# EdgeConv with a segment maximum: the search samples' masks moved ahead of the clears, computed by rounding and in two halves, and one register for the bound of the scatters

## The chip, the core and the metric

The kernel runs on one core of one Trainium2 chip. The metric is the device time of one execution in microseconds, the median of several runs.

## What is computed

One layer of a graph network over N = 12500 nodes with 64 channels and E = 400000 edges, which are sorted by their destination `dst`:

```python
h = maximum(layernorm(x), 0)
feat = concatenate([h[dst], h[src] - h[dst]], axis=-1)
m = maximum(feat @ W1 + b1, 0) @ W2 + b2
out = segment_max(m, dst)          # 0 for a node without edges
return x + out
```

The first product splits: with W1 in an upper half U and a lower half V, `feat @ W1` is `h[dst] @ (U - V) + h[src] @ V`. So the kernel makes two tables with a row for each node, a = h(U - V) + b1 and b = hV, and each edge needs a[dst] + b[src].

## The kernel before

**Stages.** The edges lie in 128 lanes of 3125 consecutive edges, one lane for each partition. In the main loop a chunk is 12 edges of every lane (260 chunks, and a tail of 5 edges). For each chunk GpSimd (POOL) gathers the rows b[src] with one indirect DMA for each edge column (L382), 11 or 12 for a chunk and 2868 in all, into a ring of 18 slots. The rows a[dst] come otherwise: an array `a_edges` in HBM is filled with zeros by 51 large stores that SyncE (SP) issues (L323, each waits for the one four before it), then each node's row of a is scattered by POOL to the place of the node's first edge (L405, 100 indirect DMAs), and a fill along each lane on VectorE (DVE, L887) spreads it over the node's edges. TensorE (PE) turns and multiplies, ScalarE (ACT) applies the relu, DVE keeps a running maximum (L915), and the states go to HBM. At the end POOL gathers each node's last state (L438, 100 indirect DMAs), DVE adds b2 and x, and SP stores the result.

**The search ahead of it.** The scatter needs the first edge of each node. `dst` is cut into 2500 blocks of 160 edges, and the first `dst` of each block is a sample. The 2500 samples stand in 125 partitions of 20 columns (NP = 125, SCOLS = 20); nodes are numbered 100 to a partition (NJ = 100), and 101 boundaries (SEARCHES) are sought for each of the 125 rows. DVE makes three masks over 20 columns: `above` and `inside` (125 wide: is the sample's node row below this row, is it this row) and `column` (101 wide: is the sample's place in its row below this boundary). PE counts with 40 matmuls (L618, L619, one of `above` and one of `inside` with `column` for each sample column) into one PSUM tile. DVE turns the count to a block number (L770, L771, `blk_idx`), and that releases POOL's first search DMA.

Where a sample's node row comes from is what the change touches: before, L758 compares the sample with all 125 row bases (`base` = rank times 100), L759 sums the answers, L760 makes the row number of the sum, L761 the place in the row.

**After the search starts.** POOL issues 101 search DMAs (L390), one after the other, each fetching one block of 160 for each of 125 rows into a ring of 28 buffers: from the 29th on, a search waits until ACT has counted the block 28 before it (L456, `blk_used`). ACT's counts are written out between its other work: `evacuate(g)` for 25 groups of four node columns, three counts after each. A group needs DVE's a rows (L825), which need the reciprocal of the deviation (L803) and PE's products (L641). DVE's order ahead of that is fixed by hand: clears, masks, block numbers, five times a mean, a subtraction and a variance (`centre`, `variance`: L782 to L788), the weights (L799, L801), the reciprocal, the a rows.

When the searches are issued POOL waits for the b table's stores, gathers the first 14 chunks, waits for `scatter_ready` and for the zero stores (`zeros_stored`), scatters, gathers four more chunks, and from there follows the ring of 18.

**Order on DVE at the start**, L734 to L767: clear the diagonal of W2 (frees POOL's loads of W2), clear `zero_rows` (L735, frees SP's zero stores), small clears (L736 to L739), clear the 32 spare partitions of `a_rows` (L740), the two pages `page` (L741), the diagonal of W1 (L742), three small ones, then the ranks (L748, L749), then the wait for the samples' load (1562.5 KB, SP's first two DMAs, L302) and the masks. `a_rows` holds the masks too: they are a view of its first bytes. `page` shares its bytes with the a rows' buffer and is first loaded by ACT (L519, waits for `page_left`). A `link` around an instruction makes DVE wait for that instruction's own end before the next.

**The bound of the scatters.** An indirect DMA with `bounds_check=E - 1` leaves out rows whose index is larger (nodes without edges). The number is put in a register ahead of each of these DMAs.

```python
for j in range(a, min(b, SEARCHES)):
    if j >= BLK_RING:
        pool.wait_ge(blk_used, j - BLK_RING + 1)
```

Of the kernel before, what the change touches and what calls it, by code (L numbers as in the profile page):

```python
# [9 lines left out]
ALU = mybir.AluOpType  # L10
ACT = mybir.ActivationFunctionType
AX_X = mybir.AxisListType.X

FLT_MAX = 3.4028234663852886e38
EPS = 1e-5
P = 128


def edge_conv(nc, x, src, dst, W1, b1, W2, b2, out):
# [11 lines left out]
    NP = 125  # L31
# [6 lines left out]
    SAMPLES = E // BLOCK  # L38
    SCOLS = SAMPLES // NP
    assert SCOLS * NP == SAMPLES  # L40
    BLK_RING = 28
# [46 lines left out]
    with ExitStack() as ctx:  # L88
# [49 lines left out]
        rank = sb("rank", [P, P + 1])  # L138
        base = sb("base", [P, P])

# [214 lines left out]
        def _(pool):  # L355
# [44 lines left out]
            for s in range(ZQ):  # L400
                pool.wait_ge(zeros_stored[s], 16 * ZEROS // ZQ)

            def scatter_a(a, b):
                for j in range(a, b):
                    nc.gpsimd.indirect_dma_start(  # L405
                        out=a_edges, out_offset=at(first_idx, j), in_=a_rows[:, j, :], in_offset=None,
                        bounds_check=E - 1, oob_is_err=False).then_inc(a_scattered, 16)

# [28 lines left out]
            for j in range(NJ):  # L437
                nc.gpsimd.indirect_dma_start(  # L438
                    out=a_rows[:, j, :], out_offset=None, in_=states, in_offset=at(last_idx, j),
                    bounds_check=E - 1, oob_is_err=False).then_inc(maxima[j // BATCH], 16)  # L440

# [171 lines left out]
        def _(pe):  # L613


            pe.wait_ge(samples_marked, 1)
            for m in range(SCOLS):
                nc.tensor.matmul(ps_s[0:NP, 0:SEARCHES], above[0:NP, m, 0:NP], ones_b[0:NP, :], start=m == 0, stop=False)  # L618
                last = nc.tensor.matmul(ps_s[0:NP, 0:SEARCHES], inside[0:NP, m, 0:NP], column[0:NP, m, :],  # L619
                                        start=False, stop=m == SCOLS - 1)  # L620
# [104 lines left out]
        def _(dve):  # L725
# [9 lines left out]
            nc.vector.memset(zero_rows, 0.0).then_inc(zero_row_set, 1)  # L735
            nc.vector.memset(eps[:, :], EPS)  # L736
            nc.vector.memset(blk_idx[:, :], 0)
            nc.vector.memset(first_idx[:, :], int(OUT_OF_RANGE))
            nc.vector.memset(last_idx[:, :], int(OUT_OF_RANGE))  # L739
            nc.vector.memset(a_rows[SPARE:, :, :], 0.0)  # L740
            nc.vector.memset(page[:, :, :], 0.0).then_inc(page_left, 1)  # L741
            link(nc.vector.memset(w1_diag[:, :, :, :], 0.0))  # L742
            nc.vector.memset(ones_b[:, :], 1.0)
            nc.vector.memset(dst_all[0:1, 0:1], -1)
            nc.vector.memset(ones_h[:, :], 1.0)

            dve.wait_ge(pool_ranks, 2)
            link(nc.vector.tensor_copy(rank[:, :], rank_i[:, :]))  # L748
            link(nc.vector.tensor_scalar(base[:, :], rank[:, 0:P], float(NJ), None, ALU.mult))  # L749
            dve.wait_ge(samples_loaded, 32)  # L750
            link(nc.vector.tensor_copy(smp[0:NP, 0, :], smp_i[0:NP, :]))
            def nodes(values, n):
                return values[0:NP, 0:n].rearrange("p (o n) -> p o n", o=1).to_broadcast((NP, SCOLS, n))

            def samples(k, n):
                return smp[0:NP, k, :].rearrange("p (m o) -> p m o", o=1).to_broadcast((NP, SCOLS, n))

            link(nc.vector.tensor_tensor(above[0:NP, :, 0:NP], nodes(base, NP), samples(0, NP), ALU.is_gt))  # L758
            link(nc.vector.tensor_reduce(smp[0:NP, 1, :], above[0:NP, :, 0:NP], AX_X, ALU.add))  # L759
            link(nc.vector.tensor_scalar(smp[0:NP, 2, :], smp[0:NP, 1, :], -1.0, float(NP - 1), ALU.mult, ALU.add))  # L760
            link(nc.vector.scalar_tensor_tensor(smp[0:NP, 3, :], smp[0:NP, 2, :], -float(NJ), smp[0:NP, 0, :],  # L761
                                                ALU.mult, ALU.add))
            nc.vector.tensor_tensor(inside[0:NP, :, 0:NP], nodes(rank, NP), samples(2, NP), ALU.is_equal)
            nc.vector.tensor_tensor(column[0:NP, :, :], nodes(rank, SEARCHES), samples(3, SEARCHES),
                                    ALU.is_gt).then_inc(samples_marked, 1)
            dve.wait_ge(pool_const, 3)
# [3 lines left out]
            link(nc.vector.tensor_scalar(blk[0:NP, :], ps_s[0:NP, 0:SEARCHES], -1.0, 0.0, ALU.add, ALU.max))  # L770
            nc.vector.tensor_copy(blk_idx[0:NP, :], blk[0:NP, :]).then_inc(blk_ready, 1)  # L771

            def piece(q):
# [23 lines left out]
            for h in range(2):  # L797
                half = slice(h * C, (h + 1) * C)
                nc.vector.tensor_tensor(w1_diag[half, h, 0, :], w1_raw[half, 0, :], w1_raw[half, 1, :],  # L799
                                        ALU.subtract).then_inc(w1_ready, 1)  # L800
                nc.vector.tensor_copy(w1_diag[half, h, 1, :], w1_raw[half, 1, :]).then_inc(w1_ready, 1)  # L801
            dve.wait_ge(sd_ready, PIECES)
            link(nc.vector.reciprocal(stat[0:NP, :, 4, :], stat[0:NP, :, 3, :]))  # L803
# [235 lines left out]
```

## Time and profile before

| | us |
|---|---|
| runs | 4085.41, 4079.10, 4081.74; median 4081.74 |
| the profiled execution: its time | 4073.29 |
| its span | 4071.5 |
| POOL busy, of the span | 3053.3 (75%) |
| PE busy | 2888.8 (71%) |
| DVE busy | 2410.9 (59%) |
| ACT busy | 850.4 (21%) |

The profile is one execution with times from the start of its span; 1.8 us of the execution's time lie outside the span. Busy time leaves out instructions that only move a register, branch, or issue a DMA from a sequencer. An engine's name with a q (POOLq, ACTq, SPq) is its sequencer. PEld is the loading of PE's weights. "Idle before" is the engine's idle time ahead of an instruction, with what ended it; "issue" is idle time in which the engine waited for nothing that the profile shows. L12 is line 12 of the kernel.

### The profile page before, as it was taken

To read this page: it belongs to the slowest core of one execution; us is meant where nothing else is said; L and a number is where in the kernel's file an instruction comes from. 1 tells how busy PE (TensorE), PEld (TensorE's weight loads), DVE (VectorE), ACT (ScalarE), POOL (GpSimd) and SP (SyncE) were. 2 spreads that over 40 slices of the span, in tenths; PEclk is the share of its full clock that TensorE was granted. 3 is DMA by queue.
4 is the path that set the end of the run, shared out by engine and by line. 5 is a ranking of instruction groups with operands and counts; after the bars stand their busy time and mean duration, and the time that the engine had idled before them with its cause. 6 is when DMAs were issued, how large, how long until landed. Compare 5 with 4: busy or idle time off the path is not lost.

```text
span 4071.5 us, 47102 instructions
## 1 busy us (share of the span) xinstructions
PE 2888.8 (71%) x14651; PEld 1613.3 (40%) x14651; DVE 2410.9 (59%) x7589; ACT 850.4 (21%) x3260; POOL 3053.3 (75%) x3189
## 2 busy tenths in 40 slices
PE   3200099999878887878887877787887877887820
PEld 2100055555444444444444444444444444444410
DVE  5110188888666666666666666666666666666631
ACT  4420032222112212112112112112112112112100
POOL 5777777777777777777777777777777777777767
PEclk8555599999999999999999999999999999999955
DMA  9993133333333333333333333333333333333331
GB/s 372 378 414 147 37 101 105 107 107 104 82 85 85 82 85 86 81 86 86 81 85 85 84 83 85 82 85 86 81 85 85 82 84 86 81 85 85 85 85 47
DMA packets 198940, 443.48 MB, mean 109 GB/s; under 512 B 61989, under 2 KB 66658, under 8 KB 187946
## 3 DMA queue, kind: packets, MB, share of 16 engines
q1 hardware_dynamic: 54890, 219.23, 16.3%
q0 software_dynamic: 103312, 109.12, 12.9%
q10 hardware_dynamic: 40487, 112.13, 7.4%
q8 instruction: 116, 1.90, 0.2%
q14 instruction: 135, 1.11, 0.1%
HBM read 222.67 MB, written 217.71 MB: 108 GB/s over the span
## 4 chain that ended last, share of the span: by engine, by line
POOL 63%; issue 20%; PE 12%; DVE 2%; DMA 1%; ACT 1%; ACTq 0%; POOLq 0%; DVEq 0%; SPq 0%
POOL rows L382 58%; PE ps_g L680 10%; POOL a_edges L405 2%; POOL a_rows L438 2%; PE ps_m L699 2%; PE ps_t L690 1%; DMA blocks<-in_dst_dram,blk_idx 1%; ACT zt L456 0%; ACT shared L483 0%; DMA b_table<-shared 0%; DVE state L915 0%; PE ps_m L641 0%; DVE shared L784 0%; DVE stat L788 0%; DVE stat L782 0%
## 5 line engine op out<-in xcount | busy, mean ns | idle before, releaser
L382 POOL DMA_INDIRECT rows<-b_table,src_idx x2868 | 2740.7, 956 | 874.1 <-issue 873.2
L680 PE MATMUL ps_g<-shared,dst_all 128*128 128x512 bf16 x9509 | 2216.6, 389 | 84.7 <-DVE dst_all L944 84.4
L680 PEld LDWEIGHTS ps_g<-shared,dst_all 128*128 128x128 bf16 x9509 | 936.4, 101 | 1178.5 <-DVE dst_all L944 110.7
L887 DVE SCALAR_TENSOR_TENSOR a_fill<-a_fill,keep 128x64 f32<-128x64 f32 x3125 | 875.3, 280 | 173.9 <-DMA a_fill<-a_edges 154.6
L915 DVE SCALAR_TENSOR_TENSOR state<-state,keep,ps_m 128x64 f32<-128x64 f32 x3125 | 862.5, 276 | 83.7 <-PE ps_m L699 64.4
L901 DVE TENSOR_TENSOR rows<-rows,a_fill 128x512 f32<-128x512 f32 (+1 forms) x521 | 270.5, 560 | 1022.8 <-DMA rows<-b_table,src_idx 1022.5
L699 PE MATMUL ps_m<-w_diag,zt 128*128 128x128 f32 x3126 | 496.2, 318 | 498.1 <-ACT zt L565 494.2
L699 PEld LDWEIGHTS ps_m<-w_diag,zt 128*128 128x128 f32 x3126 | 446.4, 223 | 609.0 <-ACT zt L565 597.4
L543 ACT ACTIVATE dst_all<-ident_h,key_octet 128x128 f16<-128x128 f16 x257 | 102.7, 400 | 2421.5 <-DVE state L915 2421.1
L553 ACT ACTIVATE dst_all<-ps_g,dst_all 128x64 f32<-128x64 f32 x2056 | 450.0, 344 | 0.0
L690 PE MATMUL ps_t<-ident,rows 128*128 128x128 f32 x1563 | 216.1, 275 | 230.3 <-DVE rows L901 230.3
L690 PEld LDWEIGHTS ps_t<-ident,rows 128*128 128x128 f32 x1563 | 188.1, 142 | 282.0 <-DVE rows L901 234.8
L565 ACT ACTIVATE zt<-ps_t 128x512 f32<-128x512 f32 (+1 forms) x521 | 221.9, 476 | 273.6 <-PE ps_t L690 224.1
L953 DVE TENSOR_REDUCE rows<-dst_all 128x64 f32<-128x512 f32 x257 | 263.3, 1024 | 0.0
L944 DVE TENSOR_TENSOR dst_all<-ps_s,page_keys 128x1664 bf16<-128x1664 f32 x129 | 242.7, 1882 | 2.6 <-PE ps_s L669 2.6
L944 DVE TENSOR_TENSOR dst_all<-ps_x,page_keys 128x1664 bf16<-128x1664 f32 x128 | 240.9, 1882 | 0.0
L390 POOL DMA_INDIRECT blocks<-in_dst_dram,blk_idx x101 | 103.1, 1021 | 54.1 <-DVE blk_idx L771 23.6
L669 PE MATMUL ps_s<-dst_all,ones_h 128*128 128x128 f16 x129 | 33.0, 256 | 133.4 <-ACT dst_all L543 133.4
L438 POOL DMA_INDIRECT a_rows<-states,last_idx x100 | 103.4, 1034 | 32.1 <-issue 30.2
L405 POOL DMA_INDIRECT a_edges<-a_rows,first_idx x100 | 98.3, 983 | 30.5 <-issue 30.5
L1013 DVE TENSOR_TENSOR a_rows<-a_rows,b_rows 125x640 f32<-125x640 f32 x10 | 8.5, 846 | 123.0 <-DMA a_rows<-states,last_idx 123.0
L669 PEld LDWEIGHTS ps_s<-dst_all,ones_h 128*128 128x128 f16 x129 | 15.4, 119 | 133.8 <-issue 133.8
(116 smaller groups left out, 446.6 us busy)
## 6 DMA issues: line engine op xcount, KB each, us to landing
a_edges<-rows SPq DMA_DIRECT2D x80, 1250.0 KB, 14.8
a_fill<-a_edges SPq DMA_DIRECT2D x260, 384.0 KB
states<-state ACTq DMA_DIRECT2D x260, 384.0 KB, 2.4
rows<-b_table,src_idx POOLq DMA_INDIRECT x2868, 2.4
a_fill<-b_table ACTq DMA_DIRECT2D x12, 256.0 KB, 8.9
shared<-in_x_dram SPq DMA_DIRECT2D x5, 560.0 KB
b_table<-shared ACTq DMA_DIRECT2D x5, 560.0 KB
a_table<-a_rows ACTq DMA_DIRECT2D x1, 2800.0 KB
```

The lines of the kernel that those rows point to most:

```text
L382: nc.gpsimd.indirect_dma_start(out=rows[:, c % RING, t * C:(t + 1) * C], out_offset=None, in_=b_table, in_offset=at(src_idx[:, q % SRC_RIN ...
L438: nc.gpsimd.indirect_dma_start(out=a_rows[:, j, :], out_offset=None, in_=states, in_offset=at(last_idx, j), bounds_check=E - 1, oob_is_err ...
L553: last = nc.scalar.activation(masked[:, o, :], ps_g[:, n % 2, o * C:(o + 1) * C], ACT.Copy, scale=octet_is[:, c % MARKS, o:o + 1])
L565: last = nc.scalar.activation(zt[:, g, 0:full], ps_t[:, g, 0:full], ACT.Relu)
L680: last = nc.tensor.matmul(ps_g[:, half, :], key_is[:, half, g, :], table[:, g, t, :], start=(g, t) == (0, 0), stop=g == PAGES - 1)
L690: last = nc.tensor.transpose(ps_t[0:m * C, g, a * C:a * C + P], rows[:, k % RING, t * C:(t + m) * C], ident[:, :])
L699: last = nc.tensor.matmul(ps_m[:, g, a * C:(a + m) * C], zt[0:m * C, g, a * C:a * C + P], w2_pair[0:m * C, 0:m * C], start=True, stop=True)
L887: nc.vector.scalar_tensor_tensor(here, before, flag(c, 0, t), here, ALU.mult, ALU.add).then_inc(fill_step, 1)
L901: nc.vector.tensor_tensor(rows[:, c % RING, part], rows[:, c % RING, part], a_fill[:, c % AE_RING, part], ALU.add).then_inc(z_ready, 1)
L915: nc.vector.scalar_tensor_tensor(state[:, half, t * C:(t + 1) * C], before, flag(c, 1, t), ps_m[:, g, r * C:(r + 1) * C], ALU.min, ALU.max ...
L944: nc.vector.tensor_tensor(key_is[:, half, :, :], ps_k[half].rearrange("p (o e) -> p o e", o=1).to_broadcast((P, PAGES, P)), page_keys[:, : ...
L953: nc.vector.tensor_reduce(rows[:, c % RING, W - C:W], masked[:, :, :].rearrange("p o c -> p c o"), AX_X, ALU.add).then_inc(chosen, 1)
```

## The change

Three things are done.

- On DVE the samples' masks come ahead of most clears. Ahead of them stay the clears of W2's diagonal, of `zero_rows`, of `blk_idx` and of `ones_b`. Behind them, ahead of the block numbers: `eps`, `first_idx`, `last_idx`, one element of `dst_all`, `ones_h`, W1's diagonal. Behind the block numbers: `page`. Behind the weights and ahead of the reciprocal: the spare partitions of `a_rows`.
- A sample's node row is found by rounding: the sample is divided by 100 less a half, and 1.5 times 2^23 is added and taken off again, each with one small instruction. The comparison with the bases and its sum go. The three masks are made for ten columns and then for the other ten, and PE counts the first ten when they are ready.
- The bound E - 1 is put in a register once, for the scatters and the final gathers.

```diff
--- before
+++ after
@@ -37,6 +37,8 @@
     BLOCK = 160
     SAMPLES = E // BLOCK
     SCOLS = SAMPLES // NP
+    SHALF = SCOLS // 2
+    TO_WHOLE = 1.5 * (1 << 23)
     assert SCOLS * NP == SAMPLES
     BLK_RING = 28
     BATCH = 10
@@ -136,7 +138,6 @@
         smp = sb("smp", [P, 4, SCOLS])
         rank_i = sb("rank_i", [P, P + 1], I32)
         rank = sb("rank", [P, P + 1])
-        base = sb("base", [P, P])
 
         marks = a_rows[:, :, :].rearrange("p j c -> p (j c)").bitcast(BF16)[:, 0:3 * SCOLS * P].rearrange(
             "p (k m n) -> p k m n", k=3, n=P)
@@ -400,11 +401,13 @@
             for s in range(ZQ):
                 pool.wait_ge(zeros_stored[s], 16 * ZEROS // ZQ)
 
+            last_edge = pool.to_reg(E - 1)
+
             def scatter_a(a, b):
                 for j in range(a, b):
                     nc.gpsimd.indirect_dma_start(
                         out=a_edges, out_offset=at(first_idx, j), in_=a_rows[:, j, :], in_offset=None,
-                        bounds_check=E - 1, oob_is_err=False).then_inc(a_scattered, 16)
+                        bounds_check=last_edge, oob_is_err=False).then_inc(a_scattered, 16)
 
             scatter_a(0, BATCH)
             pool.wait_ge(lane_idx_ready, 1)
@@ -437,7 +440,7 @@
             for j in range(NJ):
                 nc.gpsimd.indirect_dma_start(
                     out=a_rows[:, j, :], out_offset=None, in_=states, in_offset=at(last_idx, j),
-                    bounds_check=E - 1, oob_is_err=False).then_inc(maxima[j // BATCH], 16)
+                    bounds_check=last_edge, oob_is_err=False).then_inc(maxima[j // BATCH], 16)
 
 
         @block.scalar
@@ -613,8 +616,9 @@
         def _(pe):
 
 
-            pe.wait_ge(samples_marked, 1)
             for m in range(SCOLS):
+                if m % SHALF == 0:
+                    pe.wait_ge(samples_marked, m // SHALF + 1)
                 nc.tensor.matmul(ps_s[0:NP, 0:SEARCHES], above[0:NP, m, 0:NP], ones_b[0:NP, :], start=m == 0, stop=False)
                 last = nc.tensor.matmul(ps_s[0:NP, 0:SEARCHES], inside[0:NP, m, 0:NP], column[0:NP, m, :],
                                         start=False, stop=m == SCOLS - 1)
@@ -733,42 +737,44 @@
 
             nc.vector.memset(w2_diag[:, :, :], 0.0).then_inc(w2_cleared, 1)
             nc.vector.memset(zero_rows, 0.0).then_inc(zero_row_set, 1)
+            nc.vector.memset(blk_idx[:, :], 0)
+            nc.vector.memset(ones_b[:, :], 1.0)
+
+            dve.wait_ge(pool_ranks, 2)
+            link(nc.vector.tensor_copy(rank[:, :], rank_i[:, :]))
+            dve.wait_ge(samples_loaded, 32)
+            link(nc.vector.tensor_copy(smp[0:NP, 0, :], smp_i[0:NP, :]))
+            link(nc.vector.tensor_scalar(smp[0:NP, 1, :], smp[0:NP, 0, :], 1.0 / NJ, 0.5 / NJ - 0.5, ALU.mult, ALU.add))
+            link(nc.vector.tensor_scalar(smp[0:NP, 1, :], smp[0:NP, 1, :], TO_WHOLE, None, ALU.add))
+            link(nc.vector.tensor_scalar(smp[0:NP, 2, :], smp[0:NP, 1, :], -TO_WHOLE, None, ALU.add))
+            link(nc.vector.scalar_tensor_tensor(smp[0:NP, 3, :], smp[0:NP, 2, :], -float(NJ), smp[0:NP, 0, :],
+                                                ALU.mult, ALU.add))
+
+            def nodes(values, n):
+                return values[0:NP, 0:n].rearrange("p (o n) -> p o n", o=1).to_broadcast((NP, SHALF, n))
+
+            def samples(k, h, n):
+                return smp[0:NP, k, h * SHALF:(h + 1) * SHALF].rearrange("p (m o) -> p m o", o=1).to_broadcast((NP, SHALF, n))
+
+            for h in range(2):
+                now = slice(h * SHALF, (h + 1) * SHALF)
+                nc.vector.tensor_tensor(inside[0:NP, now, 0:NP], nodes(rank, NP), samples(2, h, NP), ALU.is_equal)
+                nc.vector.tensor_tensor(above[0:NP, now, 0:NP], nodes(rank, NP), samples(2, h, NP), ALU.is_gt)
+                nc.vector.tensor_tensor(column[0:NP, now, :], nodes(rank, SEARCHES), samples(3, h, SEARCHES),
+                                        ALU.is_gt).then_inc(samples_marked, 1)
             nc.vector.memset(eps[:, :], EPS)
-            nc.vector.memset(blk_idx[:, :], 0)
             nc.vector.memset(first_idx[:, :], int(OUT_OF_RANGE))
             nc.vector.memset(last_idx[:, :], int(OUT_OF_RANGE))
-            nc.vector.memset(a_rows[SPARE:, :, :], 0.0)
-            nc.vector.memset(page[:, :, :], 0.0).then_inc(page_left, 1)
-            link(nc.vector.memset(w1_diag[:, :, :, :], 0.0))
-            nc.vector.memset(ones_b[:, :], 1.0)
             nc.vector.memset(dst_all[0:1, 0:1], -1)
             nc.vector.memset(ones_h[:, :], 1.0)
-
-            dve.wait_ge(pool_ranks, 2)
-            link(nc.vector.tensor_copy(rank[:, :], rank_i[:, :]))
-            link(nc.vector.tensor_scalar(base[:, :], rank[:, 0:P], float(NJ), None, ALU.mult))
-            dve.wait_ge(samples_loaded, 32)
-            link(nc.vector.tensor_copy(smp[0:NP, 0, :], smp_i[0:NP, :]))
-            def nodes(values, n):
-                return values[0:NP, 0:n].rearrange("p (o n) -> p o n", o=1).to_broadcast((NP, SCOLS, n))
-
-            def samples(k, n):
-                return smp[0:NP, k, :].rearrange("p (m o) -> p m o", o=1).to_broadcast((NP, SCOLS, n))
-
-            link(nc.vector.tensor_tensor(above[0:NP, :, 0:NP], nodes(base, NP), samples(0, NP), ALU.is_gt))
-            link(nc.vector.tensor_reduce(smp[0:NP, 1, :], above[0:NP, :, 0:NP], AX_X, ALU.add))
-            link(nc.vector.tensor_scalar(smp[0:NP, 2, :], smp[0:NP, 1, :], -1.0, float(NP - 1), ALU.mult, ALU.add))
-            link(nc.vector.scalar_tensor_tensor(smp[0:NP, 3, :], smp[0:NP, 2, :], -float(NJ), smp[0:NP, 0, :],
-                                                ALU.mult, ALU.add))
-            nc.vector.tensor_tensor(inside[0:NP, :, 0:NP], nodes(rank, NP), samples(2, NP), ALU.is_equal)
-            nc.vector.tensor_tensor(column[0:NP, :, :], nodes(rank, SEARCHES), samples(3, SEARCHES),
-                                    ALU.is_gt).then_inc(samples_marked, 1)
+            link(nc.vector.memset(w1_diag[:, :, :, :], 0.0))
             dve.wait_ge(pool_const, 3)
             nc.vector.tensor_scalar(nid_half[0:NP, :], nid_i[0:NP, :], -0.5, None, ALU.add).then_inc(consts_set, 1)
 
             dve.wait_ge(samples_counted, 1)
             link(nc.vector.tensor_scalar(blk[0:NP, :], ps_s[0:NP, 0:SEARCHES], -1.0, 0.0, ALU.add, ALU.max))
             nc.vector.tensor_copy(blk_idx[0:NP, :], blk[0:NP, :]).then_inc(blk_ready, 1)
+            nc.vector.memset(page[:, :, :], 0.0).then_inc(page_left, 1)
 
             def piece(q):
                 return xs[0:NP, q * PJ:(q + 1) * PJ, :]
@@ -799,6 +805,7 @@
                 nc.vector.tensor_tensor(w1_diag[half, h, 0, :], w1_raw[half, 0, :], w1_raw[half, 1, :],
                                         ALU.subtract).then_inc(w1_ready, 1)
                 nc.vector.tensor_copy(w1_diag[half, h, 1, :], w1_raw[half, 1, :]).then_inc(w1_ready, 1)
+            nc.vector.memset(a_rows[SPARE:, :, :], 0.0)
             dve.wait_ge(sd_ready, PIECES)
             link(nc.vector.reciprocal(stat[0:NP, :, 4, :], stat[0:NP, :, 3, :]))
             def lanes():
```

## Rows read from the trace of the kernel before

**Rows 1.** The page's chain that ended last, shares by engine

```profile
POOL 63%; issue 20%; PE 12%; DVE 2%; DMA 1%; ACT 1%; ACTq 0%; POOLq 0%; DVEq 0%; SPq 0%
```

**Rows 2.** What POOL waited for: us in total, times, longest us

```profile
POOL rows L382 <- issue: 873.2, 2865, 0.3
...
POOL blocks L390 <- DVE blk_idx L771: 23.6, 1, 23.6
```

**Rows 3.** Timeline, 5 to 30 us: start, us, engine, line, tile

```profile
5.33 5.39 DVE L740 MEMSET a_rows<- 32x6400 f32 x1 [1.37 <-issue]
...
10.98 0.91 DVE L741 MEMSET a_fill<- 128x1024 f32 x1 [0.26 <-issue]
...
12.96 0.18 DVE L751 CAST smp<-rows 125x20 f32<-125x20 int32 x1
13.17 2.77 DVE L758 TENSOR_TENSOR a_rows<-base,smp 125x2500 bf16<-125x2500 f32 x1
...
18.97 0.18 DVE L761 SCALAR_TENSOR_TENSOR smp<-smp 125x20 f32<-125x20 f32 x1
19.19 2.77 DVE L763 TENSOR_TENSOR a_rows<-rank,smp 125x2500 bf16<-125x2500 f32 x1
21.87 2.26 DVE L764 TENSOR_TENSOR a_rows<-rank,smp 125x2020 bf16<-125x2020 f32 x1
...
24.18 0.35 PE L618 MATMUL ps_s<-ones_b,a_rows 125*125 125x101 bf16 x1 [24.18 <-DVE a_rows L764]
...
28.38 0.31 PE L619 MATMUL ps_s<-a_rows 125*125 125x101 bf16 x1
...
29.52 1.03 POOL L390 DMA_INDIRECT blocks<-in_dst_dram,blk_idx  x1 [23.62 <-DVE blk_idx L771]
```

**Rows 4.** DMA packets that start in the ninth, and in the tenth microsecond

```profile
DMA packets 57, 0.19 MB, mean 188 GB/s; under 512 B 14, under 2 KB 14, under 8 KB 56
...
DMA packets 72, 0.24 MB, mean 239 GB/s; under 512 B 20, under 2 KB 20, under 8 KB 72
```

**Rows 5.** Timeline, DVE's subtractions and POOL's searches under them

```profile
30.88 1.50 DVE L784 TENSOR_TENSOR shared<-shared,stat 125x1280 f32<-125x1280 f32 x1
...
32.13 1.07 POOL L390 DMA_INDIRECT blocks<-in_dst_dram,blk_idx  x1 [0.30 <-issue]
...
38.55 1.49 DVE L784 TENSOR_TENSOR shared<-shared,stat 125x1280 f32<-125x1280 f32 x1
39.13 1.72 POOL L390 DMA_INDIRECT blocks<-in_dst_dram,blk_idx  x1 [0.30 <-issue]
```

**Rows 6.** Timeline: reciprocal, first a rows, first count, 29th search

```profile
54.07 0.78 DVE L803 RECIPROCAL stat<-stat 125x100 f32<-125x100 f32 x1
...
57.45 0.86 DVE L825 SCALAR_TENSOR_TENSOR a_rows<-ps_m,stat,b_rows 125x64 f32<-125x64 f32 x4 [2.60 <-PE ps_m L641]
...
59.46 0.21 ACT L456 ACTIVATION_READ_ACCUMULATOR zt<-blocks,nid_half 125x1 f32 x1
...
67.73 0.95 POOL L390 DMA_INDIRECT blocks<-in_dst_dram,blk_idx  x1 [0.30 <-issue]
```

**Rows 7.** The scatters' line: ns min/median/max, first and last start

```profile
L405 POOLq MOVE  x100: 29/29/29, 347.1 to 475.2; - x100
L405 POOL DMA_INDIRECT a_edges<-a_rows,first_idx x100: 982/982/1031, 362.2 to 491.0; - x100
```

**Rows 8.** Timeline, what ends waits for the b table and the zero stores

```profile
151.89 2.75 ACTq L506 DMA_DIRECT2D a_fill<-b_table  x2
...
163.41 0.94 POOL L382 DMA_INDIRECT rows<-b_table,src_idx  x1 [0.30 <-issue]
...
341.78 0.11 DVE L970 MEMSET state<- 128x64 f32 x1 [61.98 <-DMA a_edges<-rows]
...
362.16 1.03 POOL L405 DMA_INDIRECT a_edges<-a_rows,first_idx  x1 [0.30 <-issue]
```

**Rows 9.** The line of POOL's loads of W2, at 4.9 and 5.4 us

```profile
L375 POOL DMA_DIRECT2D w_diag<-in_L_gnn_W_dram x2: 521/526/532, 4.9 to 5.4; - x2
```

## The prediction, made before the change was run

> **What bounds the kernel now.** I read the chain of waits first: POOL carries 63% of the span, and most of the 20% called issue is POOL's too [rows 1, 2]. Then what POOL waited for. Its gathers have 873.2 us of idle time ahead of them, in 2865 pieces of at most 0.3 us that end on nothing: that is the gap between any two of its DMAs, not a wait. The one long wait ahead of the loops is 23.6 us for the block numbers [rows 2]. So POOL issues DMA after DMA from 29.52 us on, and what starts it earlier moves everything behind it, as long as no wait opens later. Third, the timeline ahead of 29.52 [rows 3]: clears on DVE to 12.9, the samples' chain and masks to 24.2, PE's counts to 28.7, block numbers, POOL. DVE stands in all of it, and no row shows it waiting for the samples: the CAST at 12.96 follows at once on the work before it.
>
> **The sum, part by part** (times on the clock of the profiled execution).
>
> *Start of the samples' chain.* Two clears leave the path, the spare rows (5.39 us) and the pages (0.91), and some small ones [rows 3]. What is left ahead is short, W2's diagonal, the zero rows and three small instructions, and DVE is through with it about when the 5.39 us clear started, at 5.3. Then the samples' load is late next. Its packets are the only ones over 8 KB at this time: one of 57 starts in the ninth microsecond, none of 72 in the tenth [rows 4]. So the load lands after 8, and not after 12.96, when the CAST used it. I take 10.2: nearer the lower end, since only the last packet's writing and its semaphore are left. From 12.96 to 10.2: 2.8 us earlier (bounds 0 and 5.0).
>
> *From the CAST to the first mask.* Now 12.96 to 19.19, 6.23 us, with the comparison (2.77) and the sum over it as large pieces. After it: the CAST (0.21 to the next start), three small instructions with a link each (0.21 each) and the place in the row (0.22, from 18.97 to 19.19) [rows 3], 1.06 us. Saved 5.2.
>
> *Masks.* Now two: 19.19 to PE's start at 24.18, 4.99 us. After it three, as `above` was the comparison that has just been taken out: two at 2.68 (19.19 to 21.87) and one at 2.31 (21.87 to 24.18) [rows 3], 7.67 us, halves or not. Three more instructions cost something between nothing and 0.2 us each; I take 0.1 in all. Lost 2.8.
>
> *Counts in halves.* PE's 40 matmuls start from 24.18 to 28.38, 0.108 apart [rows 3]. The first 20 (2.2 us) fit under the second half's masks (3.8 us), so the last 20 alone stand behind the masks: saved 2.2. Without that cover, nothing. The six small clears and the node numbers now follow the masks on DVE, some 1 us, under PE's last 2.4 us. DVE queues nothing else there.
>
> Together POOL starts 2.8 + 5.2 - 2.8 + 2.2 = 7.3 us earlier, once the terms are rounded less (2.76 + 5.17 - 2.78 + 2.15).
>
> *The pages' clear* now lies behind the block numbers, and the next `centre` 0.91 us later as seen from POOL's first search. Who waits: ACT's squares, the variances, the a rows. It also shifts the subtractions against the searches. A search that starts under a subtraction ends 0.82 us after it: the one at 32.13 ends at 33.20, the subtraction at 32.38; the one at 39.13 takes 1.72 us and ends 0.81 after 40.04 [rows 5]. A plain DMA of POOL takes 0.94 [rows 8]. With the first subtraction 0.91 later it ends at 33.29, and that search at 34.1 in place of 33.2. From there both sides keep their distance. Lost 0.9 (bounds: a gain of 0.8 where the phase happens to miss one, a loss of 1.8 where it hits two).
>
> By the Trainium skill ("SBUF — State Buffer", Who interferes with whom) a VectorE instruction with two SBUF inputs takes only the shared read interface, while writing descriptors needs the write interface, so such a subtraction should not hold POOL's DMAs at all, and the sum would be 7.3. The rows above do not bear it out here.
>
> *The spare rows' clear* now lies between W1's diagonal and the reciprocal. The reciprocal starts at 54.07, the first a rows at 57.45, 3.38 later, because PE's products are late [rows 6]. After it: 5.39 + 0.78 = 6.17, so 2.8 of it are not covered. With the pages' 0.9 the a rows and ACT's counts come 3.7 us later than POOL's start. POOL's 29th search needs the first count: 59.67 against 67.73 now, 8.1 us of room [rows 6], of which 3.7 go. The counts' later pace is that of groups with three counts each, as before. No cost, unless the slip exceeds 8 us.
>
> *Behind the search.* ACT loads the first page at 151.89, which needs the b table stored; POOL's first gather comes at 163.41 [rows 8]. 11.5 us of room less 3.7. The zero stores do not move with POOL: they are done at 341.78, and POOL needs them for 362.16 [rows 8]. Its sequencer runs ahead (a MOVE for the DMA at 362.2 stands at 347.1 [rows 7]), so it will stand at them for about a microsecond, with some 14 us of issued work left. No bubble.
>
> *The register.* 200 times a MOVE of 29 ns goes. It stands on POOL's sequencer, 15 us ahead of its DMA, and the gap between DMAs is 0.30 us with a MOVE (scatter) and without one (gather) [rows 7, 8]. I take nothing. Bounds: 0, as one register read 200 times adds no work, and a gain of 200 x 29 ns = 5.8 us.
>
> *Sum:* 7.3 - 0.9 = **6.4 us less**. The profiled execution took 4073.29, so it would come to 4066.9; it lies 8.4 us under the median of the three runs, 4081.74, and against that the forecast is **4075.3 us**, 0.16% less. About 0.2%, 8.2 us, is what a measurement here can tell from no change, so the likeliest verdict is "within 0.2%".
>
> **Rivals.**
>
> *DVE's clears are held by POOL's descriptors (slower).* The spare rows' clear now runs while POOL issues DMAs 0.94 of every 1.25 us. If it advanced in the gaps alone, a quarter of the time, 5.39 us would become 22 and the pages' 0.91 some 3.8. The a rows would slip by 3.8 + 22 + 0.8 - 3.4 = 23 us, 8.1 of them have room, and POOL would stand 15 us at its 29th search: 7.3 less 15, about 8 us slower, 4090. It decides from a slip of 8 us. Against it: the same clear at 5.33 to 10.72 ran beside a DMA issue of POOL, and that took 521 to 532 ns both times [rows 3, 9]. Chance 5%.
>
> *POOL is held by the clears.* The reverse, as under the subtractions: 5.39 + 0.91 us of POOL's time. 6.4 - 6.3 leaves nothing, 4081.6. Against it are the same rows. 8%.
>
> *The register pays.* If the MOVEs do delay the DMAs: 6.4 + 5.8 = 12.2, 4069.5. For it: a scatter takes 982 ns, a gather 940 [rows 7, 8]; against it: the bound stays, only its source changes. If all 40 ns went, 200 times, 14.4, 4067.3. 10%.
>
> *No hold under the subtractions*, as in the sentence on the skill: 7.3, 4074.4. The rows speak against it. 8%.
>
> *It does not do what it says:* the samples land no earlier than the CAST used them, or PE's first half waits for the second half's masks after all. Without the 2.8, 3.6 less, 4078.1; without the 2.2, 4.2 less, 4077.5. 7%.
>
> **How the numbers follow.** The forecast has the other 62%. The first rival is slower; the second and fifth fall within 0.2%. Of the forecast and the fourth, 70%, about three tenths may pass 8.2 us: a gain of 1 to 2 us more from an early landing or a lucky phase, with runs that lie 6.3 us apart. That is 20%, and with the register 30%. Slower: 5% and 2 for the runs' scatter. Within 0.2%: the rest, 63%. The range goes from 4066 (the register with the early landing) to 4083 (POOL held, with the runs' scatter).
>
> **What would show it.** In the changed profile: the CAST of the samples at about 10.2 after a wait for their load; five small links and six half masks; PE's first 20 matmuls done before the last mask; POOL's first search at about 22.2, and no POOL wait over 0.3 us from there to the last gather; the first search under a subtraction about 0.9 longer than its counterpart; scatters at 982 ns as before, with no MOVE beside them. The prediction is wrong where the first search starts later than 24, where a search waits for a count, or where a scatter takes clearly less than 0.98.

## The result, and the profile after

The changed kernel takes 4069.57 us (median of 20 runs, 4062.96 to 4081.87), the kernel before 4075.64 in 20 runs made beside them; the ratio is 0.9985, 95% interval [0.9978, 0.9992]. That is 6.1 us less, 0.15%, within the 0.2% that the prediction called no change. It had forecast 6.4 us less. The interval is a gain of 3.3 to 9.0 us. The level of the kernel before lies 6 us under the three runs that the prediction started from, so ratios are the thing to compare.

What released POOL in the changed kernel, in the view of POOL's waits (us in total, times, longest us):

```profile
POOL rows L383 <- issue: 873.3, 2864, 0.3
...
POOL blocks L391 <- DVE blk_idx L776: 17.3, 1, 17.3
...
POOL blocks L391 <- ACT zt L459: 8.2, 27, 0.3
...
POOL rows L383 <- PE ps_t L694: 1.2, 4, 0.3
```

Against [rows 2] the wait for the block numbers is 17.3 us in place of 23.6, and no other wait has opened: every piece behind it is the 0.3 us between two DMAs. The timeline of the changed kernel to POOL's first search (start, us, engine, line, tile):

```profile
11.10 0.18 DVE L746 CAST smp<-rows 125x20 f32<-125x20 int32 x1 [7.17 <-DMA rows<-in_dst_dram]
...
11.94 0.18 DVE L750 SCALAR_TENSOR_TENSOR smp<-smp 125x20 f32<-125x20 f32 x1
12.16 1.46 DVE L761 TENSOR_TENSOR a_rows<-rank,smp 125x1250 bf16<-125x1250 f32 x1
...
16.17 0.34 PE L622 MATMUL ps_s<-ones_b,a_rows 125*125 125x101 bf16 x1 [16.17 <-DVE a_rows L763]
...
20.03 0.34 PE L622 MATMUL ps_s<-ones_b,a_rows 125*125 125x101 bf16 x1 [1.48 <-DVE a_rows L763]
...
22.44 0.27 DVE L775 TENSOR_SCALAR blk<-ps_s 125x101 f32<-125x101 f32 x1 [1.53 <-PE ps_s L623]
...
23.24 1.03 POOL L391 DMA_INDIRECT blocks<-in_dst_dram,blk_idx  x1 [17.32 <-DVE blk_idx L776]
```

It answers to [rows 3]. DVE now waits 7.17 us for the samples' load, the chain to the first mask takes 1.06 us in place of 6.23, PE's second half starts at 20.03, and POOL at 23.24 in place of 29.52, 6.3 us earlier.

The profiled execution is a trap all the same: it took 4081.87 us, the longest of the 20, and the one of before 4073.29. The gathers' line of the kernel before (ns min/median/max, first and last start in us):

```profile
L382 POOL DMA_INDIRECT rows<-b_table,src_idx x2868: 940/944/1462, 163.4 to 3907.0; - x192
```

The gathers' and the scatters' lines of the changed kernel:

```profile
L383 POOL DMA_INDIRECT rows<-b_table,src_idx x2868: 941/947/1466, 157.9 to 3915.4; - x192
...
L408 POOL DMA_INDIRECT a_edges<-a_rows,first_idx x100: 982/985/1034, 358.0 to 487.0; - x100
```

The scatters end at 487.0 with 491.0 in [rows 7], 4 us earlier, but the last gather starts at 3915.4, 8 us later than before (3907.0). The median gather and the median scatter are 3 ns longer, and over 2868 gathers that alone is 8.6 us. The last experiment below asks whether that is the change's.

### The profile page after: what moved, and what is told of

Its sections match the earlier page's. It is cut to its first block, busy times and chain, and to the rows that moved or that the text cites. A ratio compares the mean times of both kernels' runs of the same rounds, so it can differ in the third digit from the quotient of the medians.

```text
span 4080.1 us, 46650 instructions
## 1 busy us (share of the span) xinstructions
PE 2857.7 (70%) x14394; PEld 1617.0 (40%) x14651; DVE 2408.3 (59%) x7592; ACT 849.8 (21%) x3260; POOL 3068.6 (75%) x3189
## 4 chain that ended last, share of the span: by engine, by line
POOL 63%; issue 21%; PE 12%; DMA 2%; DVE 1%; ACT 1%; ACTq 0%; POOLq 0%; SPq 0%; DVEq 0%
POOL rows L383 58%; PE ps_g L684 9%; POOL a_rows L441 3%; POOL a_edges L408 2%; PE ps_m L703 2%; PE ps_t L694 1%; DMA blocks<-in_dst_dram,blk_idx 1%; DMA b_table<-shared 0%; ACT zt L459 0%; DVE state L922 0%; PE ps_m L645 0%; DMA rows<-in_dst_dram 0%; ACT shared L486 0%; DVE shared L790 0%; DVE stat L794 0%
## 5 line engine op out<-in xcount | busy, mean ns | idle before, releaser
L684 PE MATMUL ps_g<-shared,dst_all 128*128 128x512 bf16 x9252 | 2157.4, 389 | 128.2 <-DVE dst_all L951 119.8
L894 DVE SCALAR_TENSOR_TENSOR a_fill<-a_fill,keep 128x64 f32<-128x64 f32 x3125 | 873.4, 279 | 168.4 <-DMA a_fill<-a_edges 149.2
L441 POOL DMA_INDIRECT a_rows<-states,last_idx x100 | 104.5, 1045 | 31.6 <-issue 30.2
```

The costliest lines, as they stand in the source:

```text
L441: nc.gpsimd.indirect_dma_start(out=a_rows[:, j, :], out_offset=None, in_=states, in_offset=at(last_idx, j), bounds_check=last_edge, oob_is ...
L684: last = nc.tensor.matmul(ps_g[:, half, :], key_is[:, half, g, :], table[:, g, t, :], start=(g, t) == (0, 0), stop=g == PAGES - 1)
L894: nc.vector.scalar_tensor_tensor(here, before, flag(c, 0, t), here, ALU.mult, ALU.add).then_inc(fill_step, 1)
```

## The experiments

Three theories stood against each other: that the earlier start of POOL's first search is the whole gain; that the register pays; and that clears which now run beside the searches take something back. Then there was the question of what makes runs of one kernel differ by more than the change.

**The order alone**, without the register (the bound goes back in the scatters and in the final gathers alike):

```diff
-            last_edge = pool.to_reg(E - 1)
...
-                        bounds_check=last_edge, oob_is_err=False)
+                        bounds_check=E - 1, oob_is_err=False)
```

> The changed kernel with the bound as a constant again, so 200 MOVEs are back. Theory (the earlier start of POOL's first search is the whole gain, the register nothing): the first search at 23.2 us as in the changed kernel, scatters at 985 ns with a 29 ns MOVE some 15 us ahead of each on POOL's sequencer, and the time as the changed kernel's, 0.10 to 0.20% under the kernel before. Rival (the MOVEs delay the DMAs): up to 5.8 us slower than the changed kernel, so no different from the kernel before.

Ratio to the kernel before 0.9988 [0.9979, 0.9997]. The first search came at 22.18, 1.1 us ahead of the changed kernel's, as the samples' load landed 1.1 us earlier in this execution (CAST at 10.05). The scatters' line of this kernel reads:

```profile
L406 POOLq MOVE  x100: 29/29/29, 345.1 to 467.9; - x100
L406 POOL DMA_INDIRECT a_edges<-a_rows,first_idx x100: 982/982/1031, 354.8 to 483.6; - x100
```

The MOVEs are there, 9.7 us ahead of the first scatter, and the gain is there without the register.

**The register alone**, in the kernel before:

```diff
+            last_edge = pool.to_reg(E - 1)
...
-                        bounds_check=E - 1, oob_is_err=False)
+                        bounds_check=last_edge, oob_is_err=False)
```

> The kernel before with the register alone. Theory: the first search at 29.5 us, scatters at 982 ns with the same 0.30 us between them, and the time within 0.07% of the kernel before. Rival (the register pays): 5.8 to 8 us faster, 0.14 to 0.2%, with scatters at 0.94 us or gaps under 0.30.

Ratio 1.0001 [0.9992, 1.001]. The first search at 29.53, and the scatters' line:

```profile
L407 POOL DMA_INDIRECT a_edges<-a_rows,first_idx x100: 982/982/1032, 361.9 to 490.7; - x100
```

No MOVE, and the same 982 ns. The register gives nothing that shows, and the 5.8 us (0.14%) of the rival lie outside the interval: what it removes was done by POOL's sequencer ahead of time.

**The masks and counts in one piece again:**

```diff
-    SHALF = SCOLS // 2
+    SHALF = SCOLS
...
-            for h in range(2):
+            for h in range(1):
```

> The changed kernel with the masks and counts in one piece again. Theory: PE's 40 matmuls all start behind the last mask, and the first search comes 2.0 to 2.3 us later than the changed kernel's 23.2, at 25.2 to 25.5; the time 2 us longer, too little for the timing to show. Rival (the halves hide nothing, since three more instructions and the hand-over eat it): the first search at 23.2 to 24.

Its timeline, from the samples' CAST to POOL:

```profile
10.22 0.18 DVE L746 CAST smp<-rows 125x20 f32<-125x20 int32 x1 [6.30 <-DMA rows<-in_dst_dram]
...
11.28 2.77 DVE L761 TENSOR_TENSOR a_rows<-rank,smp 125x2500 bf16<-125x2500 f32 x1
...
18.94 0.35 PE L622 MATMUL ps_s<-ones_b,a_rows 125*125 125x101 bf16 x1 [18.94 <-DVE a_rows L763]
...
23.27 0.27 DVE L775 TENSOR_SCALAR blk<-ps_s 125x101 f32<-125x101 f32 x1 [3.45 <-PE ps_s L623]
...
24.07 1.03 POOL L391 DMA_INDIRECT blocks<-in_dst_dram,blk_idx  x1 [18.16 <-DVE blk_idx L776]
```

The samples' load landed 0.9 us earlier in this execution, so the stretch from the CAST has to be compared, not the start of the search: 13.85 us here, 12.14 in the changed kernel (11.10 to 23.24). The halves are worth 1.7 us beside this kernel, short of the 2.0 to 2.3 expected. Masks take 7.66 us whole and 7.87 in halves; what is behind them takes 4.33 and 2.41. In the kernel before, the same 40 counts took 4.55 (24.18 to 28.73): here the last matmuls start 0.055 us apart (22.90, 22.95, 23.01) in place of 0.108, so this kernel loses less than the prediction reckoned. The timing, 0.9999 [0.999, 1.0008], cannot show it, as expected.

**The spare rows' clear in the wait for the samples**, the pages' clear behind the weights:

```diff
             nc.vector.memset(ones_b[:, :], 1.0)
+            nc.vector.memset(a_rows[SPARE:, :, :], 0.0)
...
-            nc.vector.memset(page[:, :, :], 0.0).then_inc(page_left, 1)
...
-            nc.vector.memset(a_rows[SPARE:, :, :], 0.0)
+            nc.vector.memset(page[:, :, :], 0.0).then_inc(page_left, 1)
```

> The changed kernel with the clear of the spare rows put into DVE's wait for the samples' load (7.2 us idle, the clear takes 5.4 and 1.4 ahead of it), and the pages' clear behind the weights. Theory: the first search stays at 23.2 to 23.4 us; the first subtraction comes 1 us earlier as seen from POOL, so the third search takes 1.1 us and not 2.08, and POOL's 29th search starts 0.9 to 1.0 us earlier; the first count comes some 4 us earlier and 7 to 8 us ahead of the 29th search in place of 3.9. The time 1 us under the changed kernel's. Rival (the search under the first subtraction is not stretched by the clear's place): the third search at 2 us as before.

The timeline of the changed kernel, the first subtraction and the third search:

```profile
25.62 1.49 DVE L790 TENSOR_TENSOR shared<-shared,stat 125x1280 f32<-125x1280 f32 x1
25.86 2.08 POOL L391 DMA_INDIRECT blocks<-in_dst_dram,blk_idx  x1 [0.30 <-issue]
```

The same two in the timeline of this kernel:

```profile
24.38 1.50 DVE L790 TENSOR_TENSOR shared<-shared,stat 125x1280 f32<-125x1280 f32 x1
25.64 1.06 POOL L391 DMA_INDIRECT blocks<-in_dst_dram,blk_idx  x1 [0.30 <-issue]
```

In both the search ends 0.82 to 0.83 us after the subtraction (27.94 after 27.11, 26.70 after 25.88), so its length depends on when it met it. The 29th search comes 38.2 us after the first here (23.03 to 61.20), 39.2 in the changed kernel (23.24 to 62.47): the pages' place costs 1.0 us. Ratio 0.9982 [0.9973, 0.9991], beside 0.9988 for the order alone in the same comparison; the intervals overlap.

**The spare rows' clear three times over**, to find where the slip of the counts begins to cost:

```diff
+            link(nc.vector.memset(a_rows[SPARE:, :, :], 0.0))
+            link(nc.vector.memset(a_rows[SPARE:, :, :], 0.0))
             nc.vector.memset(a_rows[SPARE:, :, :], 0.0)
```

> The changed kernel with the clear of the spare rows done three times over at its new place, each after the one before. In the changed kernel the first count ends 3.9 us ahead of the 29th search. Two more clears (5.4 us each, 1.4 ahead of each) put the first count 13.6 us later. Theory (room, then a stall one for one): the first searches as before to the 28th, then POOL stands some 9.7 us, the 29th search at about 72 us in place of 62.5, and everything behind it shifts: 10 us slower than the changed kernel, about 0.1% slower than the kernel before. Rival (the counts catch up and POOL never stands, or the clears hold POOL's DMAs): no gap at the 29th search, or searches of over 2 us under the clears.

Its timeline, the searches beside the second and third clear, and the 29th:

```profile
58.39 0.95 POOL L391 DMA_INDIRECT blocks<-in_dst_dram,blk_idx  x1 [0.30 <-issue]
59.64 0.95 POOL L391 DMA_INDIRECT blocks<-in_dst_dram,blk_idx  x1 [0.30 <-issue]
60.89 0.94 POOL L391 DMA_INDIRECT blocks<-in_dst_dram,blk_idx  x1 [0.30 <-issue]
72.12 0.94 POOL L391 DMA_INDIRECT blocks<-in_dst_dram,blk_idx  x1 [10.29 <-ACT zt L459]
```

The searches under the clears keep their 0.95 us, and the clears keep their 5.39: neither holds the other, which takes away two of the prediction's rivals. The 29th search stands 10.0 us beyond the usual gap, one for one with what exceeds the room. Ratio 1.0004 [0.9995, 1.0014], so the gain is gone; the 10 us more than the changed kernel that the theory asks for would be about 1.001, inside the interval.

**The main loop's additions left out but for one column:**

```diff
+                    one = slice(g * GROUP * C, g * GROUP * C + 1)
-                    nc.vector.tensor_tensor(rows[:, c % RING, part], rows[:, c % RING, part],
-                                            a_fill[:, c % AE_RING, part], ALU.add).then_inc(z_ready, 1)
+                    nc.vector.tensor_tensor(rows[:, c % RING, one], rows[:, c % RING, one],
+                                            a_fill[:, c % AE_RING, one], ALU.add).then_inc(z_ready, 1)
```

> The changed kernel, which in the main loop adds one column in place of 512 (or 256) of a to b: the sum of the two tables' rows is left out but for that column, so the output is not the layer's. Theory (the scatter between executions and chips lies in gathers that stand under these additions, which have two inputs in SBUF): the gathers' mean falls from 956 to 970 ns to about 950, their sum by 15 to 60 us, and the time by as much, 0.4 to 1.5% under the kernel before. Rival (something else stretches them, memory or the queue): mean and time as in the changed kernel.

Ratio 0.9951 [0.9936, 0.9966], in four runs (4051.41 to 4053.40). Groups by line, the gathers (xcount | busy us, mean ns | idle before): here of the kernel with three clears, measured beside this one with the additions whole.

```profile
L383 POOL DMA_INDIRECT rows<-b_table,src_idx x2868 | 2740.3, 955 | 874.1 <-issue 872.9 <-PE ps_t L694 1.2
```

The same group of this kernel:

```profile
L383 POOL DMA_INDIRECT rows<-b_table,src_idx x2868 | 2726.2, 951 | 874.0 <-issue 872.8 <-PE ps_t L694 1.2
```

The idle time is the same; the busy time differs by 14.1 us, about what the ratios differ by (0.9951 beside the changed kernel's 0.9985, 14 us). So the gathers' length is not fixed. On another occasion, when the kernel before took 4106.83 us in place of 4072.31, the same group of the order alone was longer still:

```profile
L383 POOL DMA_INDIRECT rows<-b_table,src_idx x2868 | 2774.0, 967 | 874.1 <-issue 872.9 <-PE ps_t L692 1.2
```

The timeline of the changed kernel in its main loop shows how one grows:

```profile
2017.19 1.03 DVE L908 TENSOR_TENSOR rows<-rows,a_fill 128x512 f32<-128x512 f32 x2 [4.50 <-DMA rows<-b_table,src_idx]
2017.24 1.47 POOL L383 DMA_INDIRECT rows<-b_table,src_idx  x1 [0.30 <-issue]
```

It is the search under the subtraction again: 0.94 us becomes 1.47, and the gather ends at 2018.71, 0.8 after the first of the two additions (0.70 us in this kernel's groups by form).

Counted over whole traces, the same holds of the rest. In the order alone 201 gathers take over 1.0 us; each ends 0.81 to 0.83 us after a VectorE instruction with two inputs in SBUF. For 122 of them, which lose 54 us against the median gather, it is an addition. In the kernel with three clears 53 gathers are held by additions and lose 14 us; here none is, and of the 153 long ones left 139, with 14.5 us, stand under the fill (L894). What decides is which starts first. In the trace of the order alone, additions met 320 gathers already begun and late enough to be stretched past 1.0 us, and held none; of those that began behind the addition's start, the 43 within about 0.045 us were not held by it either, and the later ones all were.

**Each addition in pieces of 128 columns:**

```diff
+                    for u in range(0, n, 2):
+                        some = slice((g * GROUP + u) * C, (g * GROUP + min(u + 2, n)) * C)
+                        last = nc.vector.tensor_tensor(rows[:, c % RING, some], rows[:, c % RING, some],
+                                                       a_fill[:, c % AE_RING, some], ALU.add)
+                    last.then_inc(z_ready, 1)
```

> The changed kernel with each addition of 512 columns in four of 128. Theory (a gather that starts under an addition stands until that instruction ends, so shorter ones hold it less): the gathers that stand under additions lose at most 0.2 us each in place of 0.56, the gathers' mean falls by some 4 to 12 ns and the time by 10 to 35 us, 0.4 to 1% under the kernel before. Rival (pieces that follow at once hold POOL as one does): mean and time as in the changed kernel, 0.1 to 0.2% under the kernel before.

Ratio 0.9949 [0.9935, 0.9962]: 4052.20 us (4049.94 to 4053.52), with the whole sum done. The timeline of this kernel at such a place of the loop:

```profile
2005.68 1.30 DVE L910 TENSOR_TENSOR rows<-rows,a_fill 128x128 f32<-128x128 f32 x6 [4.47 <-DMA rows<-b_table,src_idx]
2005.76 1.04 POOL L383 DMA_INDIRECT rows<-b_table,src_idx  x1 [0.30 <-issue]
```

DVE needs 1.30 us for a chunk's additions in place of 1.03, and the gather that met them loses 0.1 us in place of 0.5. The gathers' mean is 951 ns.

**The samples' load in two halves:**

```diff
+            for h in range(2):
+                now = slice(h * SHALF * BLOCK, (h + 1) * SHALF * BLOCK)
                 for a, b in ROW_PARTS:
-                    sp.dma_start(dst_rows[a:b, :], dst.rearrange("(p k) -> p k", p=NP)[a:b, :]).then_inc(samples_loaded, 16)
+                    sp.dma_start(dst_rows[a:b, now], dst.rearrange("(p k) -> p k", p=NP)[a:b, now]
+                                 ).then_inc(samples_loaded[h], 16)
...
             for h in range(2):
+                place(h)
```

`place(h)` waits for a half's load and does the five small instructions for its ten columns; the pages' clear lies behind the weights.

> The changed kernel with the samples' load in two halves, ten columns each, the chain of small instructions and the masks of the first half done when its load is there, and the pages' clear behind the weights. Theory (the samples' load is what the chain waits for now): the first half starts at about 7.5 us, the second at 12.6, the first search at 20.5 to 21.0 in place of 23.2, the third search without its stretch, so POOL's 29th search 3 to 3.5 us earlier and the time as much less, about 0.2 to 0.25% under the kernel before. Rival (halves of the load land together, as all rows share the engines): the first half no earlier than 10, and the first search at 23 or later.

Its timeline, the two halves' CASTs and the first search:

```profile
7.55 0.17 DVE L751 CAST smp<-rows 125x10 f32<-125x10 int32 x1 [3.62 <-DMA rows<-in_dst_dram]
...
12.45 0.17 DVE L751 CAST smp<-rows 125x10 f32<-125x10 int32 x1
...
20.69 1.03 POOL L394 DMA_INDIRECT blocks<-in_dst_dram,blk_idx  x1 [14.79 <-DVE blk_idx L782]
```

The first half is there at 7.55, the second does not wait at all, and the 29th search comes at 58.88, 3.6 us ahead of the changed kernel's 62.47: 2.55 of that is the earlier first search, 1.0 the place of the pages' clear. Ratio 0.9972 [0.9961, 0.9984]; more than the 0.9975 to 0.998 expected, but the interval holds them.

**Both together:** two loads and split additions.

> The changed kernel with the samples' load in two halves, the pages' clear behind the weights, and each addition of the main loop in pieces of 128 columns. Theory (the two gains lie in different stages and both on POOL's queue, so they add): 0.5 to 0.8% under the kernel before, gathers' mean 950 to 951 ns, first search at 20.7. Rival (an earlier start brings other gathers under additions and gives part of it back): no better than the split alone, 0.5%.

4048.74 us, ratio 0.9943 [0.993, 0.9957], the fastest version; first search at 20.12, gathers' mean 950 ns. It beats the split alone by less than the intervals can tell. That the parts add is not contradicted, and not shown.

**The five subtractions in ten pieces each**, on top of that:

```diff
-                nc.vector.tensor_tensor(piece(q), piece(q), spread(s[:, 1, :]), ALU.subtract).then_inc(centred, 1)
+                for u in range(0, PJ, 2):
+                    some = xs[0:NP, q * PJ + u:q * PJ + u + 2, :]
+                    mean = s[:, 1, u:u + 2].rearrange("p (j o) -> p j o", o=1).to_broadcast((NP, 2, C))
+                    last = nc.vector.tensor_tensor(some, some, mean, ALU.subtract)
+                last.then_inc(centred, 1)
```

> The kernel with two loads and split additions, and besides each of the five subtractions ahead of the squares in ten pieces of two node columns. Theory (a search stands until the end of the instruction it meets): the searches of 1.57 to 1.72 us become 0.95 to 1.1, and the 29th search starts some 3 us earlier as seen from the first, 35 us behind it in place of 38.2; the time 3 us less. Rival (back-to-back pieces hold POOL as one): searches of 1.6 us or more remain.

Ratio 0.9948 [0.9934, 0.9961], no gain. Its timeline shows two reasons:

```profile
25.88 2.11 DVE L798 TENSOR_TENSOR shared<-shared,stat 125x128 f32<-125x128 f32 x10
...
27.29 1.51 POOL L394 DMA_INDIRECT blocks<-in_dst_dram,blk_idx  x1 [0.31 <-issue]
...
31.61 0.95 POOL L394 DMA_INDIRECT blocks<-in_dst_dram,blk_idx  x1 [0.30 <-issue]
...
59.84 0.94 POOL L394 DMA_INDIRECT blocks<-in_dst_dram,blk_idx  x1 [3.09 <-ACT zt L462]
```

Two of the searches that began under a subtraction were still held (1.51 and 1.31 us), the first to 0.8 after the last piece (27.99), others not at all: back-to-back pieces let POOL in sometimes, and what decides is open. And each subtraction grew from 1.49 to 2.11 us, so the counts came later and the 29th search stood 2.8 us for the first of them. The searches won 1.9 us up to the 28th (20.76 to 55.81, beside 20.12 to 57.06 in the kernel without this edit) and lost 2.8 at the ring.

**The change once more:**

> The changed kernel once more, unchanged. Theory (its profiled execution was long because POOL's every DMA took 3 ns more in it and more gathers stood under additions, neither of which the change brings): gathers at a median of 944 ns and scatters at 982 as in all other kernels, the first search at 22.2 to 23.3, the time 0.1 to 0.2% under the kernel before. Rival (the change itself slows POOL's DMAs): 947 and 985 again.

Ratio 0.9986 [0.9977, 0.9995]. Its gathers' and scatters' lines:

```profile
L383 POOL DMA_INDIRECT rows<-b_table,src_idx x2868: 940/944/1467, 157.4 to 3899.7; - x192
...
L408 POOL DMA_INDIRECT a_edges<-a_rows,first_idx x100: 982/982/1031, 354.9 to 483.7; - x100
```

The median gather and scatter are at 944 and 982 again, the last gather at 3899.7, 7.3 us ahead of the profile of the kernel before (an execution of another occasion). In this trace 44 gathers are held by additions, in the profile after 59, in the one before 42. The 3 ns belonged to that one execution; why, no run shows.

## Why the prediction held, and where a step missed

The mechanism held, and the size came out as forecast; that it did so to 0.3 us, 6.1 against 6.4, is luck, as the interval is 3.3 to 9.0 us. In the stretch that the change touches the profile gives less: POOL's 29th search starts 5.3 us earlier (62.47 in place of 67.73), and the misses of the terms, 0.9 us at the landing and 0.1 each at the masks and the pages' clear, all point the same way. In the order alone, whose load landed early, that search came 6.35 us earlier (61.38).

- *What bounds the kernel:* right. An earlier first search went through to the end wherever no new wait opened, in the order alone (register undone) and with two loads; where one opened (the clear three times over), the gain was gone.
- *Start of the chain:* 10.2 was taken; the CAST came at 11.10 and 11.13 in two executions of the change and at 10.05 to 10.79 in five of its variants that load the samples at once and wait for them. The estimate lies inside, and the landing itself varies by 1 us. In the profile after, the term is 1.9 us, not 2.8.
- *CAST to first mask:* 1.06 us, as worked out.
- *Masks and counts:* three more instructions cost 0.2 us, not 0.1. The cover of the counts was as worked out: from PE's last wait for masks to the first instruction on the block numbers it was 4.55 us before and is 2.41 now, 2.14 less against 2.15. With the rest, 12.14 us from CAST to search stood against 12.0.
- *The pages' clear:* 1.0 us lost where 0.9 was forecast, by the mechanism named. On the sentence of the Trainium skill ("SBUF — State Buffer", Who interferes with whom), marked there as inferred, that a `tensor_tensor` takes only the shared read interface while descriptor writing needs the write interface, so that it should leave these DMAs alone, the runs decide against: searches and gathers that start under such an instruction end 0.8 us behind it, and splitting the additions took 0.37% off the time (0.9949 beside 0.9986). These DMAs also read their row numbers from SBUF (`blk_idx`, `src_idx`); whether it is that reading that is held, no run shows. The same section's other sentence, that an instruction with at most one SBUF input outside the two-port modes doesn't contend, agrees with the 0.95 us searches beside the 5.39 us clears.
- *The spare rows' clear is the step that missed.* "With the pages' 0.9 the a rows and ACT's counts come 3.7 us later than POOL's start": it was 5.2 us (the first count 30.2 us after the first search before, 59.67 less 29.52; 35.4 after). The row of the clear had it in brackets, [1.37 <-issue] [rows 3], and the sum left it out: the idle time moves with the clear. The timeline of the changed kernel, from that clear to the 29th search:

```profile
50.16 5.39 DVE L808 MEMSET a_rows<- 32x6400 f32 x1 [1.39 <-issue]
...
58.40 0.21 ACT L459 ACTIVATION_READ_ACCUMULATOR zt<-blocks,nid_half 125x1 f32 x1
...
62.47 0.95 POOL L391 DMA_INDIRECT blocks<-in_dst_dram,blk_idx  x1 [0.30 <-issue]
```

  These lines of the changed kernel answer to [rows 6]: the room at the 29th search is 3.9 us (58.61 to 62.47) of 8.1. It did no harm here, and the experiment with three clears shows that it would have, from there on one for one.
- *Behind the search:* no bubble at the zero stores, as forecast (done at 343.29 and 345.77 in two executions, scatters from 357.98 and 354.88). The margin was smaller than taken: the stores were done 1.5 to 4.0 us later than the 341.78 before, and in the order alone the sequencer had 9.7 us of issued work left, not some 14.
- *The register:* nothing, as taken.
- *The scatter between runs* was put into the range without a cause. That it comes from the gathers under additions is not shown: five runs each of the three kernels with short additions spread over 3.6, 4.4 and 4.1 us, with a standard deviation of 1.5 to 1.7 us, and the kernel before beside them has 1.4 to 1.7. The shift of the whole level between two occasions (4072 and 4107 us for the kernel before) does fit: in the four traces with whole additions of the 4107 us occasion 119 to 140 gathers are held by additions and lose 52 to 61 us, in the five from the other occasions 36 to 59, which lose 10 to 21. Why more gathers start under additions on one occasion, no run shows, and no kernel with short additions was timed on that one.

## What to carry to other kernels

Where one queue of DMAs issues without a break, look at what lengthens each issue before moving its start: here the start gave 6 us, and cutting one VectorE instruction in pieces 15 us more. A piece of work that is moved takes the idle time ahead of it along, and a wait that has room (a ring of buffers) should be measured in microseconds of room before something is put in front of what feeds it. When the effect is as small as the spread of runs, compare the stretch that the change touches, between events of one execution, and leave the total to the ratio.

## What was not expected of the hardware

- An addition or subtraction of VectorE with two inputs in SBUF holds an indirect DMA that GpSimd starts while it runs to 0.8 us past its end: 0.94 us becomes up to 1.47 in the main loop and 2.08 in the search. A gather that began first is not held (0 of 320 in the order alone).
- A clear of 32 partitions by 6400 has 1.37 to 1.39 us of idle time ahead of it that no wait explains, in each of the three places where it was tried; a clear of 128 by 1024 has 0.16 to 0.28 wherever it stood (0.26 in [rows 3]).
- GpSimd's searches, gathers and scatters were 3 ns longer in one execution (medians of 949, 947 and 985 ns), and not in the other profile of the same kernel (946, 944 and 982).
